# A graph, attention and mixture-of-experts kernel on one core: 125-row loads split in two, the second normalisation rescaled from the first, the routing table computed earlier

## The chip, the cores and the metric

The kernel runs on one core of a Trainium2 chip. The metric is the device time of one execution in microseconds (us), lower being better; with several executions their median is given. The core has TensorE (PE) for matrix products and transposes, VectorE (DVE), ScalarE (ACT), GpSimd (POOL), and SyncE (SP), which here only issues transfers. The transfers of the core run on 16 DMA engines.

## The reference

The input `x` has 1250 rows of 1024 floats, and there is a graph of 40,000 edges (`src`, `dst`) over these rows. In short:

```python
xn = _layernorm(x)                       # no gain, no bias
# graph branch
h = layernorm(xn, ln_in_g, ln_in_b)      # xn is normalised a second time
h = relu(h @ W1 + b1) @ W2 + b2
for i in range(3):
    z = h + segment_sum(h[src], dst)
    z = relu(z @ Wa[i] + ba[i]) @ Wb[i] + bb[i]
    h = h + relu(layernorm(z, ng[i], nb[i]))
delta = relu(h @ Wd1 + bd1) @ Wd2 + bd2
x = x + layernorm(xn + delta, out_g, out_b) + linear_attention(xn)
# 64 experts, the best 8 for each row, weights renormalised to their sum
x = x + experts(_layernorm(x))
```

The layer norm is `(x - mean) / sqrt(var + 1e-5)`. The second normalisation works on rows whose mean is already zero and whose variance is `v / (v + 1e-5)`, where `v` is the variance of the row of `x`.

## The kernel before, in words

The 1250 rows are kept as T = 10 tiles of TP = 125 rows, in two halves of HT = 5 tiles. The program is a row of blocks; at the end of a block all engines meet, and the next block's instructions start only then. The functions in order are `normalise`, `encode` (the two products into h), `attention`, `messages` (the three graph layers), `combine`, `route` (which expert gets which rows) and `experts` (a long loop over 64 experts' weights).

**normalise** (from line 304). SP issues ten loads of an x tile, 125 rows by 4 KB each (line 319), then the column constants, W1, W2 and a first piece of the row constants (lines 320 to 323). DVE does, for one half at a time, `moments` (two `bn_stats` for each tile, line 357, and one `bn_aggr`, line 360), `root` and `apply`. `root` is the helper `inverse_root` (lines 290 to 301): add epsilon, let ACT take the square root (line 410), then the reciprocal and one Newton step on DVE. `apply` (line 375) subtracts the mean and multiplies by the root, in place. PE then transposes the tile in 8 pieces into two PSUM banks (line 401), and ACT copies them out: two wide copies for the plain normalised x (line 419), and eight narrow ones with gain and bias for the twice normalised x (line 424). Four tiles fit in PSUM at once, and a fifth waits for the semaphore `kept`. A tile is transposed twice, once as first normalised and once as normalised again; between the two, DVE runs `moments(1, .)`, `root(1, .)` and `apply(1, .)`, which compute mean and variance of the normalised rows afresh. The order on DVE is written out by hand:

```python
            moments(0, 0)
            root(0, 0, 1)
            apply(0, 0)
            moments(0, 1)
            root(0, 1, 2)
            moments(1, 0)
            root(1, 0, 3)
            apply(1, 0)
            apply(0, 1)
            moments(1, 1)
            root(1, 1, 4)
            apply(1, 1)
```

`turns` (line 313) is the order of PE's and ACT's work: first and second pass of half 0, then first and second pass of half 1. ACT's own order is at lines 429 to 437. The block ends with ACT's last copy of line 424, and `encode` starts.

**The small block after attention** (lines 867 to 892). SP issues one load of the remaining row constants: one row of 6400 floats (25.6 KB) repeated into 125 partitions (line 873). ACT and DVE meanwhile widen the edge counts (lines 879 and 885) and add the identity (line 892). Then comes `messages`: SP issues the loads of Wa and Wb, 768 KB each, in runs of 1 KB (lines 908 and 909), and PE waits for both (line 913) before its first product of line 927. DVE waits for the row constants at line 970; its first use of them is line 977.

**route** (from line 1209). After the last logits, DVE computes the softmax and the eight best experts of each row, and signals `masked` at line 1252. PE then makes the ranks of rows within experts (lines 1325 to 1332) and signals `ranked`. DVE goes on to fill `m.sel`, the selection columns that tell of each row and expert the tile, the row, and the weight in three bf16 parts (lines 1254 to 1276), and after that waits for `ranked` and computes the place of each row and the table of blocks (lines 1278 to 1320), signalling `tabled`. SP waits for `tabled`, writes the table to memory (line 1340), waits, and reads it back in one row (line 1342), waiting again; the block ends then. `experts` starts with an ACT table load (line 1453), one-hot lists on DVE, gathers on POOL.

Of the kernel before, what the change touches and what calls it, by code (L numbers as in the profile page):

```python
# [24 lines left out]
ALU = mybir.AluOpType  # L25
# [6 lines left out]
TP = 125  # L32
T = N // TP
HT = T // 2
DC = D // P
HID, DB = 512, 256
# [4 lines left out]
E, TOPK, F = 64, 8, 768  # L41
# [3 lines left out]
CHUNKS = EDGES // CE  # L45
EP = 16
CG = 2
NGROUP = CHUNKS // CG
GROUPQ = NGROUP // EP
WN = 50  # L50
# [32 lines left out]
ROWLEN = _at  # L83
# [203 lines left out]
def inverse_root(dve, act_ready, act_done, n, var, ve, y, t):  # L287

    dve.tensor_scalar(ve, var, EPS, None, ALU.add).then_inc(act_ready, 1)  # L290
    dve.wait_ge(act_done, n)
    dve.reciprocal(y, y)
    dve.drain()
    dve.tensor_tensor(t, y, y, ALU.mult)
    dve.drain()
    dve.tensor_tensor(t, t, ve, ALU.mult)
    dve.drain()
    dve.tensor_scalar(t, t, -0.5, 1.5, ALU.mult, ALU.add)
    dve.drain()
    dve.tensor_tensor(y, y, t, ALU.mult)  # L300
    dve.drain()

def normalise(nc, m, w, x, cols, rows, w1, w2):

    with ExitStack() as ctx:
# [3 lines left out]
        var_ready, root_done, xn_ready, xh_ready = sem("var_ready"), sem("root_done"), sem("xn_ready"), sem("xh_ready")  # L310
        turned, kept = sem("turned"), sem("kept")

        turns = [(which, t) for half in range(2) for which in range(2) for t in range(half * HT, (half + 1) * HT)]
        block = ctx.enter_context(nc.Block())

        @block.sync
        def _(sp):
            for t in range(T):
                sp.dma_start(m.xt[t][0:TP, :], x[t * TP:(t + 1) * TP, :]).then_inc(x_in[t], 16)
            sp.dma_start(m.cols[:], cols).then_inc(w.cols_in, 16)  # L320
            sp.dma_start(m.w1, w1.rearrange("(c p) n -> p c n", p=P)).then_inc(w.w1_in, 16)
            sp.dma_start(m.w2, w2.rearrange("(c p) n -> p c n", p=P)).then_inc(w.w2_in, 16)
            sp.dma_start(m.rows[0:TP, 0:DB], rows[:, 0:DB].to_broadcast([TP, DB])).then_inc(w.rows_in, 16)
# [23 lines left out]

        @block.vector
        def _(dve):
            def moments(which, half):  # L350

                tiles = range(half * HT, (half + 1) * HT)
                for t in tiles:
                    if which == 0:
                        dve.wait_ge(x_in[t], 16)
                    for i in range(2):
                        nc.vector.bn_stats(m.xstats[0:TP, t, 6 * i:6 * i + 6], m.xt[t][0:TP, 512 * i:512 * i + 512])
                dve.drain()
                for t in tiles:
                    nc.vector.bn_aggr(m.mv[0:TP, which, t, :], m.xstats[0:TP, t, :])  # L360
                dve.drain()

            def root(which, half, n):
                a, b = half * HT, (half + 1) * HT
                inverse_root(nc.vector, var_ready, root_done, n, m.mv[0:TP, which, a:b, 1],
                             m.ve[0:TP, a:b], m.rs[0:TP, a:b], m.nt[0:TP, a:b])
                if which == 0:
                    nc.vector.tensor_copy(m.mr[0:TP, a:b, 0], m.mv[0:TP, 0, a:b, 0])
                    nc.vector.tensor_copy(m.mr[0:TP, a:b, 1], m.rs[0:TP, a:b])

            def apply(which, half):
                for t in range(half * HT, (half + 1) * HT):
                    if which == 1:
                        dve.wait_ge(turned, turns.index((0, t)) + 1)
                    nc.vector.tensor_scalar(m.xt[t][0:TP, :], m.xt[t][0:TP, :], m.mv[0:TP, which, t, 0:1],
                                            m.rs[0:TP, t:t + 1], ALU.subtract, ALU.mult
                                            ).then_inc(xh_ready if which else xn_ready, 1)
                dve.drain()

            moments(0, 0)  # L380
            root(0, 0, 1)
            apply(0, 0)
            moments(0, 1)
            root(0, 1, 2)
            moments(1, 0)
            root(1, 0, 3)
            apply(1, 0)
            apply(0, 1)
            moments(1, 1)
            root(1, 1, 4)  # L390
            apply(1, 1)

        @block.tensor
        def _(pe):
# [10 lines left out]
        @block.scalar  # L405
        def _(act):
            def root(half, which):
                act.wait_ge(var_ready, {(0, 0): 1, (1, 0): 2, (0, 1): 3, (1, 1): 4}[half, which])
                v = slice(half * HT, (half + 1) * HT)
                nc.scalar.activation(m.rs[0:TP, v], m.ve[0:TP, v], ACT.Sqrt).then_inc(root_done, 1)  # L410

# [15 lines left out]
                    a.then_inc(kept, 1)  # L427

            root(0, 0)
            keep(0, 0)  # L430
            root(1, 0)
            root(0, 1)
            act.wait_ge(w.cols_in, 16)
            keep(0, 1)
            keep(1, 0)
            root(1, 1)
            keep(1, 1)

# [126 lines left out]
def attention(nc, m, w, wqkv, rows):  # L566
# [300 lines left out]
    with ExitStack() as ctx:  # L867
# [2 lines left out]

        @block.sync
        def _(sp):
            sp.dma_start(m.rows[0:TP, DB:ROWLEN],
                         rows[:, DB:ROWLEN].to_broadcast([TP, ROWLEN - DB])).then_inc(w.rows_in, 16)

        @block.scalar
        def _(act):
# [17 lines left out]
def messages(nc, m, w, wa, wb):  # L895
    NS = len(SPANS)
    with ExitStack() as ctx:
# [311 lines left out]
def route(nc, m, w, tabd, weights):  # L1209
    with ExitStack() as ctx:  # L1210
# [6 lines left out]
        def per_tile(v):  # L1217
            return v[0:TP, :].unsqueeze(2).to_broadcast([TP, T, E])
# [7 lines left out]
        def _(dve):  # L1226
# [22 lines left out]
            for t in range(T):  # L1249
# [5 lines left out]
            dve.drain()  # L1255
            nc.vector.reciprocal(inv[0:TP, :], topsum[0:TP, :])
            dve.drain()
            nc.vector.tensor_tensor(score, score, m.mask[0:TP, :, :], ALU.mult)
            dve.drain()
            nc.vector.tensor_tensor(score, score, per_tile(inv), ALU.mult)  # L1260

            for t in range(T):
                nc.vector.memset(m.sel[0:TP, t, :, 0], float(t))
            nc.vector.memset(m.sel[0:TP, :, :, 2], 1.0)
            nc.vector.tensor_scalar(m.sel[0:TP, :, :, 1], m.onesf[0:TP, 0:1].unsqueeze(1).to_broadcast([TP, T, E]),
                                    m.pos[0:TP, 0:1], None, ALU.mult)
            dve.drain()
            nc.vector.tensor_copy(m.sel[0:TP, :, :, 3], score)
            dve.drain()
            nc.vector.tensor_tensor(score, score, m.sel[0:TP, :, :, 3], ALU.subtract)  # L1270
            dve.drain()
            nc.vector.tensor_copy(m.sel[0:TP, :, :, 4], score)
            dve.drain()
            nc.vector.tensor_tensor(score, score, m.sel[0:TP, :, :, 4], ALU.subtract)
            dve.drain()
# [28 lines left out]
            for h in range(2):  # L1304
# [13 lines left out]
                nc.vector.tensor_scalar(s, s, float(BMAX - 1), float(P), ALU.min, ALU.mult)  # L1318
                dve.drain()
                nc.vector.tensor_copy(m.tabp[:, h, 1:2], s).then_inc(tabled, 1)  # L1320

        @block.tensor
        def _(pe):
# [388 lines left out]
```

## Time and profile before

| what | value |
| --- | --- |
| median of 3 runs | 4247.37 us (4244.05 to 4252.86) |
| the profiled execution, its own time | 4242.22 us |
| its span | 4240.4 us |
| PE busy | 3908.1 us (92%) |
| DVE busy | 2604.4 us (61%) |
| ACT busy | 1783.9 us (42%) |
| POOL busy | 614.1 us (14%) |
| mean bandwidth of the transfers | 181 GB/s |

The span runs from the first to the last instruction that the profiler recorded. The profiled execution is one of its own, 5.15 us below the median of the runs. Starts of instructions are given in us from the span's start. `L357` is line 357 of the kernel before. PE stands for products and transposes, PEld for the weight loads that overlap them. What stands in square brackets behind an instruction is the idle time of its engine just before it, and what ended it.

### The profile page before, as it was taken

Reading aid. Unit: us, or ns where it says so; the run is one execution under the profiler, and the core shown is the slowest. Engines: PE = TensorE matmul, PEld = TensorE weight load, DVE = VectorE, ACT = ScalarE, POOL = GpSimd, SP = SyncE. Lnnn points to the kernel's source line nnn. Section 1 sums busy time; section 2 is a strip of 40 time slices with the busy share of each in tenths; the row PEclk is TensorE's granted clock in tenths of the full one; section 3 lists DMA queues with packets and bytes.
Section 4 is the critical chain, followed back from the end, with each engine's and each line's share of the span. In section 5 each row is a group of like instructions: output and inputs, shape, how many; then the busy total and the mean of one; then the engine's idle time right before and its main releaser. Section 6 shows DMA issues by size and latency. Waiting matters only on the chain.

```text
span 4240.4 us, 61879 instructions
## 1 busy us (share of the span) xinstructions
PE 3908.1 (92%) x19097; PEld 3104.9 (73%) x19098; DVE 2604.4 (61%) x3887; ACT 1783.9 (42%) x2835; POOL 614.1 (14%) x1116
## 2 busy tenths in 40 slices
PE   3899996888966999999999999999999999999999
PEld 2588885454435878877887888777888888777777
DVE  4477766225666574767457555776556567777673
ACT  3111111011004463656446444665445456666563
POOL 0000000000001221221122221221212222221221
PEclk7999998998987999999999999999999999999999
DMA  2010001003125685778568666888667668888884
GB/s 79 18 31 21 26 28 41 5 0 111 58 83 188 217 285 166 262 258 306 153 204 294 218 218 193 288 291 268 218 218 230 205 223 282 288 290 293 274 288 119
DMA packets 216510, 767.46 MB, mean 181 GB/s; under 512 B 23657, under 2 KB 27105, under 8 KB 216297
## 3 DMA queue, kind: packets, MB, share of 16 engines
q1 hardware_dynamic: 183894, 648.15, 42.5%
q0 software_dynamic: 32544, 118.38, 12.3%
q8 instruction: 41, 0.67, 0.1%
q14 instruction: 31, 0.25, 0.0%
HBM read 699.05 MB, written 67.39 MB: 181 GB/s over the span
## 4 chain that ended last, share of the span: by engine, by line
issue 33%; DMA 17%; PE 9%; POOL 5%; POOLq 4%; ACT 1%; DVE 1%; DVEq 0%; SPq 0%; ACTq 0%
DMA out<-late,idx 15%; PE ps L1394 5%; PE ps L1413 3%; POOL late L1632 2%; DMA late<-in_weights 2%; POOLq L1631 2%; POOL meta L1624 1%; POOL meta L1626 1%; POOLq L1627 1%; POOLq L1623 1%; DVE wlo L1534 1%; POOLq L1652 1%; POOLq L1621 0%; ACT whi L1458 0%; PE ps L1387 0%
## 5 line engine op out<-in xcount | busy, mean ns | idle before, releaser
L1394 PE MATMUL ps<-whi,xT 128*128 128x512 f32 x5136 | 1628.9, 392 | 2.1 <-DVE xT L1550 2.1
L1534 DVE TENSOR_TENSOR wlo<-late,whi 128x1024 fp32r<-128x1024 f32 x1152 | 1350.3, 1221 | 160.0 <-ACT whi L1458 156.9
L1458 ACT ACTIVATE whi<-late 128x1024 fp32r<-128x1024 f32 x1152 | 1152.1, 1059 | 380.8 <-DMA late<-in_weights 199.8
L1394 PEld LDWEIGHTS ps<-whi,xT 128*128 128x128 f32 x5136 | 965.3, 188 | 202.1 <-issue 2.5
L1394 PE MATMUL ps<-wlo,xT 128*128 128x512 f32 x2568 | 1000.6, 390 | 0.0
L1413 PE MATMUL ps<-whi,hxT 128*128 128x512 f32 x2568 | 693.5, 400 | 0.0
L1558 DVE TENSOR_TENSOR late<-ps,late 128x256 f32<-128x256 f32 x321 | 134.7, 422 | 701.9 <-ACT late L1472 655.3
L1394 PEld LDWEIGHTS ps<-wlo,xT 128*128 128x128 f32 x2568 | 483.0, 188 | 97.3
L1413 PEld LDWEIGHTS ps<-whi,hxT 128*128 128x128 f32 x2568 | 468.9, 189 | 87.6
L1472 ACT ACTIVATE late<-ps 128x256 f32<-128x256 f32 x321 | 122.1, 381 | 595.3 <-PE ps L1394 588.5
L1413 PE MATMUL ps<-wlo,hxT 128*128 128x512 f32 x1284 | 347.9, 393 | 0.0
L1413 PEld LDWEIGHTS ps<-wlo,hxT 128*128 128x128 f32 x1284 | 243.5, 190 | 53.3
L1503 ACT ACTIVATE late<-ps,meta 128x512 f32<-128x512 f32 x214 | 134.3, 679 | 224.4 <-PE ps L1413 224.4
L1618 POOL TENSOR_TENSOR wpart<-selc 128x1 f32<-128x1 f32 x109 | 23.6, 217 | 1241.9 <-ACT selc L1468 1227.3
L650 PE MATMUL ps<-unit_high,xhi 128*125 128x256 f32 x640 | 187.1, 292 | 16.5 <-DVE xlo L745 14.9
L1540 DVE TENSOR_TENSOR late<-h,iota 125x1280 bf16 x110 | 163.8, 1489 | 61.8 <-issue 61.8
L1562 DVE TENSOR_TENSOR hxT<-ps,hxT 128x256 fp32r<-128x256 f32 x321 | 134.4, 419 | 97.2 <-ACT hxT L1476 97.2
L1653 POOL DMA_INDIRECT out<-late,idx x107 | 172.0, 1607 | 96.8 <-issue 96.8
L1403 PE MATMUL ps<-ident,late 128*128 128x128 f32 x642 | 125.9, 277 | 65.1 <-DVE late L1558 64.9
L650 PE MATMUL ps<-unit_high,xlo 128*125 128x256 f32 x640 | 180.7, 282 | 0.0
L650 PE MATMUL ps<-unit_low,xhi 128*125 128x256 f32 x640 | 180.7, 282 | 0.0
L1403 PEld LDWEIGHTS ps<-ident,late 128*128 128x128 f32 x642 | 85.2, 140 | 123.4 <-DVE late L1558 89.4
(248 smaller groups left out, 3955.2 us busy)
## 6 DMA issues: line engine op xcount, KB each, us to landing
late<-in_weights SPq DMA_DIRECT2D x1152, 512.0 KB, 5.5
arena<-in_wqkv SPq DMA_DIRECT2D x48, 256.0 KB, 2.7
arena<-in_x POOLq DMA_DIRECT2D x10, 500.0 KB, 8.9
out<-arena SPq DMA_DIRECT2D x10, 500.0 KB
xn<-arena SPq DMA_DIRECT2D x10, 500.0 KB
arena<-in_wout SPq DMA_DIRECT2D x1, 4096.0 KB, 20.6
late<-in_rows SPq DMA_DIRECT2D x1, 3125.0 KB
arena<-in_x SPq DMA_DIRECT2D x6, 500.0 KB
```

Source lines behind the costliest of these rows:

```text
L650: mm = nc.tensor.matmul(m.ps[0:TP, n % KB, 0:UNIT], xs[a][:, c, t * TP:(t + 1) * TP], us[b][i % 2][:, c, :], start=(c == 0 and k == 0), st ...
L1394: mm = nc.tensor.matmul(m.ps[:, i, :], m.xT[a][:, c, :], m.third[i][b][:, c, :], start=(c == 0 and (a, b) == PARTS[0]), stop=(c == DC - 1 ...
L1403: mm = nc.tensor.transpose(turned_at[i][:, s * P:(s + 1) * P], m.ex[:, c * P:(c + 1) * P], m.ident[:])
L1413: mm = nc.tensor.matmul(m.ps[:, 4 + half, :], m.hxT[a][:, c, :], m.down[b][:, c, half * 512:half * 512 + 512], start=(c == 0 and part == 0 ...
L1458: nc.scalar.activation(piece(m.whi, q), m.raw[q % RAW], ACT.Copy).then_inc(hi_done, 1)
L1472: nc.scalar.activation(m.ex[:, i * FT:(i + 1) * FT], m.ps[:, i, 0:FT], ACT.Silu).then_inc(silu_ready, 1)
L1503: nc.scalar.activation(m.yo[:, half * 512:half * 512 + 512], m.ps[:, 4 + half, :], ACT.Copy, scale=m.meta[:, 2, 2:3]).then_inc(y_ready, 1)
L1534: nc.vector.tensor_tensor(piece(m.wlo, q), m.raw[q % RAW], piece(m.whi, q).bitcast(F32), ALU.subtract).then_inc(lo_done, 1)
L1540: nc.vector.tensor_tensor(m.oh[0:TP, :, :], m.place[0:TP, :, bass.ds(e, 1)].to_broadcast([TP, T, P]), m.iota16[0:TP, bass.ds(at, P)].unsqu ...
L1558: nc.vector.tensor_tensor(ex, m.ps[:, i, FT:2 * FT], ex, ALU.mult).then_inc(h_ready, 1)
L1562: nc.vector.tensor_tensor(m.hxT[1][:, 2 * i:2 * i + 2, :], pair(turned_at[i]), m.hxT[0][:, 2 * i:2 * i + 2, :].bitcast(F32), ALU.subtract) ...
L1653: pool.indirect_dma_start(out=out, out_offset=bass.IndirectOffsetOnAxis(ap=m.idx[:, 1:2], axis=0), in_=m.yo, in_offset=None, compute_op=AL ...
```

## The change

There are three parts.

The loads of the ten x tiles and of the row constants behind the attention block are each issued as two transfers, of rows 0 to 111 and of rows 112 to 124 (13 rows). The semaphores that count them wait for the larger sum. The small load of line 323 and all other 125-row transfers stay as they are.

In `normalise` the statistics of the second pass are left out. The variance of the normalised row is taken as `v * r * r` from the first variance `v` and its inverse root `r`; the second pass multiplies by the inverse root of that, and subtracts no mean. The order is now: moments, root, apply and second root of half 0, the same of half 1, then the rescaling of all ten tiles. `turns` runs through all ten tiles of the first pass and then through all ten of the second, and ACT's order follows.

In `route` the lines that fill the selection columns stand behind the lines that make the table. No instruction of that block is added or taken away.

```diff
+EVEN = 112
...
-        turns = [(which, t) for half in range(2) for which in range(2) for t in range(half * HT, (half + 1) * HT)]
+        turns = [(which, t) for which in range(2) for t in range(T)]
...
             for t in range(T):
-                sp.dma_start(m.xt[t][0:TP, :], x[t * TP:(t + 1) * TP, :]).then_inc(x_in[t], 16)
+                for a, b in ((0, EVEN), (EVEN, TP)):
+                    sp.dma_start(m.xt[t][a:b, :], x[t * TP + a:t * TP + b, :]).then_inc(x_in[t], 16)
...
-            def root(which, half, n):
+            def root(half):
                 a, b = half * HT, (half + 1) * HT
-                inverse_root(nc.vector, var_ready, root_done, n, m.mv[0:TP, which, a:b, 1],
+                inverse_root(nc.vector, var_ready, root_done, 2 * half + 1, m.mv[0:TP, 0, a:b, 1],
                              m.ve[0:TP, a:b], m.rs[0:TP, a:b], m.nt[0:TP, a:b])
-                if which == 0:
-                    nc.vector.tensor_copy(m.mr[0:TP, a:b, 0], m.mv[0:TP, 0, a:b, 0])
-                    nc.vector.tensor_copy(m.mr[0:TP, a:b, 1], m.rs[0:TP, a:b])
...
+                nc.vector.tensor_copy(m.mr[0:TP, a:b, 0], m.mv[0:TP, 0, a:b, 0])
+                nc.vector.tensor_copy(m.mr[0:TP, a:b, 1], m.rs[0:TP, a:b])
+                nc.vector.tensor_tensor(m.nt[0:TP, a:b], m.rs[0:TP, a:b], m.rs[0:TP, a:b], ALU.mult)
...
+            def second_root(half):
+
+                a, b = half * HT, (half + 1) * HT
+                nc.vector.tensor_tensor(m.mv[0:TP, 1, a:b, 1], m.mv[0:TP, 0, a:b, 1], m.nt[0:TP, a:b], ALU.mult)
+                dve.drain()
+                inverse_root(nc.vector, var_ready, root_done, 2 * half + 2, m.mv[0:TP, 1, a:b, 1],
+                             m.ve[0:TP, a:b], m.rs[0:TP, a:b], m.nt[0:TP, a:b])
+
+            def rescale(half):
+                for t in range(half * HT, (half + 1) * HT):
+                    dve.wait_ge(turned, turns.index((0, t)) + 1)
+                    nc.vector.tensor_scalar(m.xt[t][0:TP, :], m.xt[t][0:TP, :], m.rs[0:TP, t:t + 1], None,
+                                            ALU.mult).then_inc(xh_ready, 1)
+
+            for half in range(2):
+                moments(half)
+                root(half)
+                apply(half)
+                second_root(half)
+            rescale(0)
+            rescale(1)
...
             root(0, 0)
+            root(0, 1)
             keep(0, 0)
             root(1, 0)
-            root(0, 1)
+            root(1, 1)
+            keep(1, 0)
             act.wait_ge(w.cols_in, 16)
             keep(0, 1)
-            keep(1, 0)
-            root(1, 1)
             keep(1, 1)
...
-            sp.dma_start(m.rows[0:TP, DB:ROWLEN],
-                         rows[:, DB:ROWLEN].to_broadcast([TP, ROWLEN - DB])).then_inc(w.rows_in, 16)
+            for a, b in ((0, EVEN), (EVEN, TP)):
+                sp.dma_start(m.rows[a:b, DB:ROWLEN],
+                             rows[:, DB:ROWLEN].to_broadcast([b - a, ROWLEN - DB])).then_inc(w.rows_in, 16)
...
-            dve.wait_ge(w.rows_in, 32)
+            dve.wait_ge(w.rows_in, 48)
...
-            nc.vector.tensor_scalar(topsum[0:TP, :], topsum[0:TP, :], 1e-20, None, ALU.add)
...
-            nc.vector.tensor_copy(m.sel[0:TP, :, :, 5], score)
-
             dve.wait_ge(ranked, 1)
...
                 nc.vector.tensor_copy(m.tabp[:, h, 1:2], s).then_inc(tabled, 1)
+
+            nc.vector.tensor_scalar(topsum[0:TP, :], topsum[0:TP, :], 1e-20, None, ALU.add)
...
+            nc.vector.tensor_copy(m.sel[0:TP, :, :, 5], score)
```

## Rows read from the trace of the kernel before

**Rows 1.** The page: its first line, and granted TensorE clock in 40 slices.

```profile
span 4240.4 us, 61879 instructions
...
PEclk7999998998987999999999999999999999999999
```

**Rows 2.** Timeline of the first block: start us, us, engine, line, operation, [idle before].

```profile
7.45 1.29 DVE L357 BATCH_NORM_STATS2 arena<-arena 125x6 f32<-125x512 f32 x2 [7.31 <-DMA arena<-in_x]
...
23.47 1.29 DVE L357 BATCH_NORM_STATS2 arena<-arena 125x6 f32<-125x512 f32 x2 [2.71 <-DMA arena<-in_x]
...
25.41 0.17 DVE L290 TENSOR_SCALAR ve<-late 125x5 f32<-125x5 f32 x1
...
27.24 3.70 DVE L375 TENSOR_SCALAR arena<-arena,late,rs 125x1024 f32<-125x1024 f32 x5
...
30.13 1.07 ACT L419 ACTIVATE arena<-ps 128x500 f32<-128x500 f32 x2 [4.30 <-PE ps L401]
...
47.34 1.29 DVE L357 BATCH_NORM_STATS2 arena<-late 125x6 f32<-125x512 f32 x2 [3.37 <-DMA late<-in_x]
...
51.53 6.02 DVE L357 BATCH_NORM_STATS2 arena<-arena 125x6 f32<-125x512 f32 x10
...
60.75 6.45 PE L401 MATMUL ps<-ident,arena 125*128 125x125 f32 x40 [25.23 <-DVE arena L375]
...
85.77 13.97 ACT L424 ACTIVATE arena<-ps,cols 128x125 f32<-128x125 f32 x40 [4.10 <-PE ps L401]
...
100.05 30.37 PE L478 MATMUL ps<-arena 128*128 128x418 f32 x78 [9.39 <-PEq L306]
```

**Rows 3.** Windows; the last three columns: PEclk, DMA share of 16 engines, GB/s.

```profile
5.00:25.00 20.00, 0.00 (x0) 0.00 (x0) 6.61 (x12) 0.00 (x0) 0.00 (x0) 1.00 0.32 128
35.00:40.00 5.00, 0.52 (x5) 0.29 (x3) 1.29 (x2) 1.73 (x4) 0.00 (x0) 0.75 1.05 235
...
1253.00:1258.00 5.00, 0.00 (x0) 0.00 (x0) 4.65 (x33) 0.00 (x0) 0.00 (x0) 0.50 1.02 406
```

**Rows 4.** Line 1337: six loads of 128 rows by 4 KB, one behind another.

```profile
L1337 SPq DMA_DIRECT2D late<-in_weights x6: 369/430/547, 1249.8 to 1252.2; - x6
...
DMA to landing us min/median/max: 3.4/6.1/9.0
```

**Rows 5.** Timeline around the load of the row constants.

```profile
712.75 0.28 SPq L873 DMA_DIRECT2D late<-in_rows  x1
...
719.89 0.39 SPq L909 DMA_DIRECT2D arena<-in_wb  x1
748.03 12.46 PE L927 MATMUL ps<-arena,h 125*128 125x418 f32 x26 [42.15 <-DMA arena<-in_wb]
```

**Rows 6.** Windows of the same stretch; last columns as in rows 3.

```profile
722.00:729.00 7.00, 0.00 (x0) 0.00 (x0) 0.00 (x0) 0.00 (x0) 0.00 (x0) 0.50 1.05 213
730.00:742.00 12.00, 0.00 (x0) 0.00 (x0) 0.00 (x0) 0.00 (x0) 0.00 (x0) 0.50 0.32 137
743.00:747.00 4.00, 0.00 (x0) 0.00 (x0) 0.00 (x0) 0.00 (x0) 0.00 (x0) 0.50 0.34 110
```

**Rows 7.** Timeline of the routing block and the start of the experts.

```profile
1261.46 0.17 DVE L1254 TENSOR_SCALAR sc<-sc 125x10 f32<-125x10 f32 x1
...
1263.57 0.24 PE L1331 MATMUL ps<-late,ones 125*128 125x64 bf16 x1
...
1274.80 1.00 DVE L1280 SCALAR_TENSOR_TENSOR h<-ps,late 125x320 f32<-125x320 f32 x2
...
1284.49 0.15 DVE L1320 CAST tabp<-late 128x1 int32<-128x1 f32 x1
...
1288.41 0.24 SPq L1342 DMA_DIRECT2D tab<-tabd  x1
1290.62 1.28 ACT L1453 ACT_TABLE_LOAD   x1 [38.27 <-PEq L1210]
```

**Rows 8.** Window over the expert loop; columns of busy time PE, PEld, DVE, ACT, POOL.

```profile
1313.00:4200.00 2887.00, 2821.90 (x13973) 2329.69 (x13972) 1856.98 (x2202) 1565.79 (x2307) 587.64 (x1057) 1.00 0.74 245
```

More of the change, by code:

```diff
@@ L349, in _, with moments @@
         def _(dve):
-            def moments(which, half):
+            def moments(half):
                 tiles = range(half * HT, (half + 1) * HT)
                 for t in tiles:
-                    if which == 0:
-                        dve.wait_ge(x_in[t], 16)
+                    dve.wait_ge(x_in[t], 32)
                     for i in range(2):
@@ L359, in moments @@
                 for t in tiles:
-                    nc.vector.bn_aggr(m.mv[0:TP, which, t, :], m.xstats[0:TP, t, :])
+                    nc.vector.bn_aggr(m.mv[0:TP, 0, t, :], m.xstats[0:TP, t, :])
                 dve.drain()
-            def root(which, half, n):
+            def root(half):
                 a, b = half * HT, (half + 1) * HT
-                inverse_root(nc.vector, var_ready, root_done, n, m.mv[0:TP, which, a:b, 1],
+                inverse_root(nc.vector, var_ready, root_done, 2 * half + 1, m.mv[0:TP, 0, a:b, 1],
@@ L366, in root @@
                              m.ve[0:TP, a:b], m.rs[0:TP, a:b], m.nt[0:TP, a:b])
-                if which == 0:
-                    nc.vector.tensor_copy(m.mr[0:TP, a:b, 0], m.mv[0:TP, 0, a:b, 0])
-                    nc.vector.tensor_copy(m.mr[0:TP, a:b, 1], m.rs[0:TP, a:b])
-            def apply(which, half):
+                nc.vector.tensor_copy(m.mr[0:TP, a:b, 0], m.mv[0:TP, 0, a:b, 0])
+                nc.vector.tensor_copy(m.mr[0:TP, a:b, 1], m.rs[0:TP, a:b])
+                nc.vector.tensor_tensor(m.nt[0:TP, a:b], m.rs[0:TP, a:b], m.rs[0:TP, a:b], ALU.mult)
@@ L372, in apply @@
+            def apply(half):
                 for t in range(half * HT, (half + 1) * HT):
[L373 to L377, printed above, removed]
-                dve.drain()
@@ L380, in _ @@
[L380 to L391, printed above, removed]
+                    nc.vector.tensor_scalar(m.xt[t][0:TP, :], m.xt[t][0:TP, :], m.mv[0:TP, 0, t, 0:1],
+                                            m.rs[0:TP, t:t + 1], ALU.subtract, ALU.mult).then_inc(xn_ready, 1)
@@ L407, in root @@
             def root(half, which):
-                act.wait_ge(var_ready, {(0, 0): 1, (1, 0): 2, (0, 1): 3, (1, 1): 4}[half, which])
+                act.wait_ge(var_ready, 2 * half + which + 1)
                 v = slice(half * HT, (half + 1) * HT)
@@ L1253, in _ @@
                 dve.drain()
-            nc.vector.tensor_scalar(topsum[0:TP, :], topsum[0:TP, :], 1e-20, None, ALU.add)
[L1255 to L1275, printed above, removed]
-            nc.vector.tensor_copy(m.sel[0:TP, :, :, 5], score)
             dve.wait_ge(ranked, 1)
@@ L1320, in _ @@
                 nc.vector.tensor_copy(m.tabp[:, h, 1:2], s).then_inc(tabled, 1)
+            nc.vector.tensor_scalar(topsum[0:TP, :], topsum[0:TP, :], 1e-20, None, ALU.add)
+            dve.drain()
+            nc.vector.reciprocal(inv[0:TP, :], topsum[0:TP, :])
+            dve.drain()
+            nc.vector.tensor_tensor(score, score, m.mask[0:TP, :, :], ALU.mult)
+            dve.drain()
+            nc.vector.tensor_tensor(score, score, per_tile(inv), ALU.mult)
+            for t in range(T):
+                nc.vector.memset(m.sel[0:TP, t, :, 0], float(t))
+            nc.vector.memset(m.sel[0:TP, :, :, 2], 1.0)
+            nc.vector.tensor_scalar(m.sel[0:TP, :, :, 1], m.onesf[0:TP, 0:1].unsqueeze(1).to_broadcast([TP, T, E]),
+                                    m.pos[0:TP, 0:1], None, ALU.mult)
+            dve.drain()
+            nc.vector.tensor_copy(m.sel[0:TP, :, :, 3], score)
+            dve.drain()
+            nc.vector.tensor_tensor(score, score, m.sel[0:TP, :, :, 3], ALU.subtract)
+            dve.drain()
+            nc.vector.tensor_copy(m.sel[0:TP, :, :, 4], score)
+            dve.drain()
+            nc.vector.tensor_tensor(score, score, m.sel[0:TP, :, :, 4], ALU.subtract)
+            dve.drain()
+            nc.vector.tensor_copy(m.sel[0:TP, :, :, 5], score)
         @block.tensor
```

## The prediction

> **What bounds the kernel now.** I read the slices of the page first [rows 1]: the clock row dips to 7 or 8 in slice 1 and at places in slices 7 to 13, and those dips are where TensorE stood still; they are the places where a change ahead of the expert loop can be worth something. Over the expert loop TensorE is busy 2821.90 of 2887.00 us [rows 8], and the change touches nothing there. So each stage ahead of it counts in full, if it is shortened at its own end.
>
> In the first block, the timeline says what ends when [rows 2]. VectorE idles for each x tile: the first is there at 7.45, the fifth at 23.47, the tenth only at 47.34. The windows show why [rows 3]: with 125-row loads in flight the DMA share is 0.32 and the rate 128 GB/s, as 5 of 16 engines would give (0.31), while loads of 128 rows run at share 1.02 and 406 GB/s. After 47.34 the second statistics (6.02 us for five tiles) and a chain of roots follow, and ACT closes the block with 40 copies in 13.97 us, ending at 99.74; encode starts at 100.05 [rows 2].
>
> Behind attention, the row constants are issued at 712.75, and PE starts at 748.03 after 42.15 us of idleness that a load of Wb ended, itself issued at 719.89 [rows 5]. From 730 to 742 the share is 0.32 again: five engines still carry the row constants. From 743 to 747 these five carry their own part of Wa and Wb (110 GB/s), which stood behind [rows 6].
>
> In route, the table's last step on VectorE starts at 1284.49, SP reads the table back at 1288.41, and the experts start at 1290.62 [rows 7]. SP's round trip is the end of that block; the selection columns, from 1261.46 to 1274.80, stand ahead of it.
>
> **Part 1, the x loads.** 112 divides by 16, so I expect 7 rows on each engine and one more on 13 of them. That rests on the two rates of rows 3. The Trainium skill, "DMA: Bandwidth & Descriptors", section on why a DMA increments its semaphore by 16, says that a transfer uses the largest number of engines up to 16 that divides its outermost size: 5 for 125, 16 for 112, 13 for 13. The trace agrees for 125 (share 0.32) and 128 (1.02); no row shows 112 or 13.
>
> A tile of 512,000 bytes at 406 GB/s takes 1.26 us, and VectorE needs 1.29 us for its statistics [rows 2, 3]. Before, the first tile came at 7.45, of which 4.0 us were its transfer (the spacing of the tiles, 16.02 / 4) and 0.8 SP's start; the rest, 2.6, stays. So the first tile lands at 0.8 + 2.6 + 1.3 = 4.7, the fifth at 9.9. SP's twenty issues cost at most 0.43 us each (median of rows 4), 8.6 together, and keep ahead of the data. Bounds: the slowest rate seen with many engines busy, 235 GB/s [rows 3], gives 2.2 us a tile and the fifth at 14.4; the fastest is the 406. I take 406, since rows 4 is six like loads in a row.
>
> **Part 2, the order in the first block.** I rebuild the chain with durations of rows 2. Fifth tile 9.9; statistics 1.29 and aggregation (25.41 - 24.76 = 0.65): 11.8. Root: 25.41 to 27.24 is 1.83, plus 0.1 for the added multiply: 13.8. Apply five tiles, 3.70: 17.5. Second root, a multiply (0.25) and the root without its two copies (1.67): 19.4. Second half: all tiles are there by 16.4, so statistics cost 6.02, aggregation 0.65, root 1.93, apply 3.70: 31.7. Its second root is handed to ACT 0.45 later, and ACT goes on at 32.4. Before that ACT had to take root(0,1) ahead of its copies, and so frees PSUM only from 18.2 on; that hides under VectorE's second half, as five tiles by 1.07 us are done by 23.6.
>
> From 32.4 ACT is the end: five tiles of wide copies, 5 x 1.07 = 5.35, then ten tiles of narrow copies, 2 x 13.97 = 27.94, then 0.3 for the block's end: 66.0. PE can be late: it stands idle from about 22 to 29 and then turns five tiles at 6.45 us [rows 2], the first of the second pass after them; I add 0.7. The ten rescalings (0.74 each, from 3.70 / 5) run from 33.9 to 41.3 under ACT. W1 and W2 (2.6 MB, at worst 235 GB/s, 11 us) have until 66. So encode starts at 66.7 in place of 100.05: **-33.3**. Bounds: slow loads cost 4.5 of it (-28.8); without the 0.7 and with an earlier first tile (1 us) it is -35.
>
> **Part 3, the row constants.** 125 x 25.6 KB = 3.2 MB at 406 GB/s take 7.9 us. They are issued at 712.75, and 3.4 - 1.3 = 2.1 us are the fixed part of a landing [rows 4]: done at 722.8. Wa and Wb go on 16 engines already. The five late engines did their part of it in 4.5 us after 743 [rows 6], so 727.3 is the earliest end; but in 722 to 729 the other eleven, which nobody held up, needed the whole time at a share of 1.05, that is to 729.5. I take 730 for PE's start: **-18.0**. Bounds: -20.7 (727.3), and, if sixteen readers of one 25.6 KB row reach only 235 GB/s, 13.6 + 4.5 us give 733: -15. The later wait for all row constants has tens of us to spare, since VectorE uses them only after PE's products. What is late next is Wb itself, behind Wa.
>
> **Part 4, the table earlier.** No instruction goes. VectorE now waits for `ranked`, which comes at 1263.57 + 0.24 = 1263.8 [rows 7], so 2.4 us of VectorE's cover are lost. Then the table takes 1274.80 to 1284.64, 9.8 us: signalled at 1273.7. SP's write and read back need 1290.62 - 1284.64 = 6.0 us: 1279.7. The selection columns need 1274.80 - 1261.46 = 13.3 us and end at 1287.0; with 0.3 for the block's end, 1287.3 against 1290.6: **-3.3**. The bound has moved from SP to VectorE. Within the 13.3 some stalls lie that need not come again (-5), or the stall may fall into both parts (-1).
>
> **Sum.** -33.3 - 18.0 - 3.3 = -54.6. The profiled execution took 4242.22 us with a span of 4240.4: it becomes 4187.6. The median of the runs shown, 4247.37, is 5.15 above it; 4247.4 - 54.6 = 4192.8. I say **4192**. The bounds of the terms give gains of 45 to 61; with 5 us for which run is the median, 4181 to 4206.
>
> **Rivals.**
>
> Loads stay narrow. If the new pieces ran on few engines too, the last tile would come at 47.3 as before. Statistics, 0.65, 1.93, 3.70 and 0.45 lead to 55.4, then 5.35 + 27.94 + 0.3: encode at 89.0, a gain of 11.1 from the statistics left out alone; nothing in part 3; 3.3 in route. That is 4233. For it: no row shows 112. Against it: share 0.32 beside 1.02 fits a divisor. 6%.
>
> Transfers pay their fixed time one after another. Each half tile would cost 3.4 us [rows 4], 6.8 a tile, the tenth at 70; the chain behind it ends at 112, 12 us later than before, part 3 gains 15, route 3.3: -6, 4241. The same page of the Trainium skill, under its rules for bandwidth, says of two transfers to disjoint partition halves not to bother, and that under 64 KB one pays mostly overhead; a 13-row piece is 53 KB. By that rule this rival is favoured. Rows 4 speak against: six loads landed in 9.0 us. 4%.
>
> Slower: the clock. Place: the expert loop, whose granted clock is 1.00 [rows 8]. The clock also has a level of half that (0.50, 1.2 GHz, in rows 6), and with 54 us less rest ahead of it the loop might be granted less. Each 0.01 of the mean costs 29 us; from a mean of 0.98 on, the gain is gone, and at 0.97 (-0.03, +87) the time is 4280. Against it: the loop has run 2887 us at 1.00 with PE at 98%, and the clock fell only where PE rested (0.75 in 35 to 40, 0.50 at 730 [rows 3, 6]). 2%.
>
> A mixed case, x tiles fast and the broadcast slow or stalled, or the reverse, lands between 4206 and 4225: 5%.
>
> **How the numbers follow.** My forecast has 83%, of which some nine in ten lie in 4181 to 4206, so the range holds about 78 to 80% with what the mixed case adds at its edge. A measurement can tell about 0.2%, 8.5 us. Faster: forecast, narrow and mixed, 0.94; the rival at 4241 is within 0.2%: 0.04; slower: the clock, 0.02.
>
> **What would show it.** Right: a DMA share near 1 from 4 to 16 us; the fifth tile's statistics near 10; ACT's line 424 as one stretch of 28 us; encode's first product near 67. The share near 1 for some 8 us behind the load of the row constants, and PE's first product of messages 17 us after that load's issue instead of 35. SP's read back ended well before VectorE's last selection column, and the experts' table load 3 us nearer to line 1331's product. Wrong: a tile spacing of 2 us or more, PE's line 401 as the releaser of ACT throughout the second pass, Wb landing later than 15 us after its issue, or a mean clock below 0.99 in the expert loop.

## The result and the profile after

The changed kernel took 4195.57 us, median of 4 runs (4193.64 to 4201.59), against 4246.26 us (4244.05 to 4252.86, 4 runs) before: a difference of the medians of 50.7 us. The ratio on record is 0.9886, with a 95% interval of 0.9873 to 0.9899, which is a gain of 43 to 54 us. The forecast was 4192, within 4181 to 4206.

The span of the profiled execution went from 4240.4 to 4191.8 us. Cut at the points where blocks or their first products start, the two profiles compare so:

| stretch | before | after | difference | forecast |
| --- | --- | --- | --- | --- |
| start to encode's first product | 100.05 | 69.47 | -30.6 | -33.3 |
| encode and attention, to the row constants' issue | 612.7 | 611.5 | -1.2 | 0 |
| that issue to the first product of messages | 35.28 | 21.88 | -13.4 | -18.0 |
| messages | 226.7 | 228.5 | +1.8 | 0 |
| combine | 275.1 | 278.8 | +3.8 | 0 |
| route, to the experts' table load | 40.80 | 37.57 | -3.2 | -3.3 |
| experts to the end | 2949.8 | 2944.0 | -5.8 | 0 |

The timeline of the first block after the change (start us, us, engine, line, operation, idle before) answers to [rows 2]. Lines have moved by a few: 358 is `bn_stats`, 426 and 431 are ACT's wide and narrow copies.

```profile
5.30 1.29 DVE L358 BATCH_NORM_STATS2 arena<-arena 125x6 f32<-125x512 f32 x2 [5.17 <-DMA arena<-in_x]
...
12.00 1.29 DVE L358 BATCH_NORM_STATS2 arena<-arena 125x6 f32<-125x512 f32 x2 [0.79 <-DMA arena<-in_x]
...
14.06 1.29 DVE L358 BATCH_NORM_STATS2 arena<-arena 125x6 f32<-125x512 f32 x2 [0.78 <-DMA arena<-in_x]
...
36.56 4.89 ACT L426 ACTIVATE arena<-ps 128x500 f32<-128x500 f32 x10
...
41.24 27.93 ACT L431 ACTIVATE arena<-ps,cols 128x125 f32<-128x125 f32 x80
...
69.47 5.71 PE L485 MATMUL ps<-arena 128*128 128x418 f32 x10 [9.36 <-PEq L307]
```

VectorE still idles ahead of each of the first five tiles, but tiles now come about 2.06 us apart in place of 4.0 (only the first two are 2.64 us apart). From 36.56 on ACT never rests: it is the end of the block, as the chain said. The windows (last three columns: granted clock, DMA share of 16 engines, GB/s) show the loads of x, then the stretch around the row constants, then the expert loop; they answer to [rows 3, 6, 8].

```profile
3.00:16.00 13.00, 0.00 (x0) 0.00 (x0) 6.93 (x15) 0.00 (x0) 1.05 (x5) 1.00 1.03 259
682.00:691.00 9.00, 0.00 (x0) 0.00 (x0) 4.88 (x14) 4.78 (x5) 0.00 (x0) 0.50 1.01 265
...
694.00:698.00 4.00, 0.00 (x0) 0.00 (x0) 0.00 (x0) 0.00 (x0) 0.00 (x0) 0.50 0.61 54
698.00:702.00 4.00, 0.00 (x0) 0.00 (x0) 0.00 (x0) 0.00 (x0) 0.00 (x0) 0.50 1.03 323
1270.00:4172.00 2902.00, 2837.50 (x14064) 2341.96 (x14063) 1858.11 (x2207) 1568.94 (x2312) 591.81 (x1060) 1.00 0.74 244
```

The share has risen from 0.32 to 1.03, which is what 16 engines occupied all the time would give; but the rate is 259 GB/s where [rows 3] have 406 at the same share. Occupied and fast are two things here. Both figures count a packet (what one engine moves at a time, for x one row) whole in the window in which it starts, so a share can pass 1. The timeline behind attention answers to [rows 5]:

```profile
680.97 0.77 SPq L881 DMA_DIRECT2D late<-in_rows  x2
...
687.80 0.54 SPq L917 DMA_DIRECT2D arena<-in_wb  x1
702.85 42.49 PE L935 MATMUL ps<-arena,h 125*128 125x418 f32 x113 [28.73 <-DMA arena<-in_wb]
```

And that of route answers to [rows 7]:

```profile
1210.23 2.81 SPq L1345 DMA_DIRECT2D late<-in_weights  x6
...
1224.29 0.24 PE L1339 MATMUL ps<-late,ones 125*128 125x64 bf16 x1
1224.57 0.89 DVE L1264 SCALAR_TENSOR_TENSOR h<-ps,late 125x320 f32<-125x320 f32 x2 [2.49 <-PE ps L1339]
...
1238.17 0.24 SPq L1350 DMA_DIRECT2D tab<-tabd  x1
...
1246.31 1.23 DVE L1328 CAST h<-arena 125x640 bf16<-125x640 f32 x1
1247.80 1.28 ACT L1461 ACT_TABLE_LOAD   x1 [35.03 <-PEq L1218]
```

VectorE waits 2.49 us for the ranks, which it did not before. SP's read back is issued at 1238.17, 9.6 us ahead of the experts' table load; the last selection column on VectorE is now what ends the block.

### The profile page after: what moved, and what is told of

It is laid out like the page before. It is cut to its first block, busy times and chain, and to the rows that moved or that the text cites. A ratio compares the mean times of both kernels' runs of the same rounds, so it can differ in the third digit from the quotient of the medians.

```text
span 4191.8 us, 61860 instructions
## 1 busy us (share of the span) xinstructions
PE 3903.0 (93%) x19097; PEld 3097.8 (74%) x19098; DVE 2589.1 (62%) x3861; ACT 1784.3 (43%) x2835; POOL 615.5 (15%) x1116
## 4 chain that ended last, share of the span: by engine, by line
issue 41%; DMA 18%; POOL 6%; POOLq 5%
DMA out<-late,idx 18%; POOL late L1640 3%; POOLq L1639 2%; POOL meta L1632 2%; POOL meta L1634 1%; POOLq L1635 1%; POOLq L1631 1%; POOLq L1660 1%; POOLq L1629 1%; POOL meta L1628 0%; POOLq L1653 0%; POOLq L1658 0%; POOLq L1663 0%; POOLq L1656 0%; POOL wpart L1626 0%
```

## The experiments

A short stretch of a profile repeats well, a whole run does not: the experts' stretch of the same code came out between 2944 and 2956 us. So the parts are compared by the stretches of their profiles, and two kernels that differ by more were timed five times each. The other eight have one run each. The four with one part of the change took 4220.88, 4241.63, 4231.25 and 4241.03 us, where the kernel before took 4238.31 beside them; the four that vary the changed kernel took 4200.68 (x as 128 rows), 4211.97 (pieces sorted), 4190.42 (Wa and Wb first) and 4199.40 (row constants as 128 rows). Two of these last four shortened their own stretch by 4 and 5.5 us and were yet above the changed kernel's 4195.57, because their experts took 2956 us where its profile has 2944.

**Each part alone.** The first four kernels are the kernel before with one part of the change each.

x loads in two pieces, old order:

```diff
-                sp.dma_start(m.xt[t][0:TP, :], x[t * TP:(t + 1) * TP, :]).then_inc(x_in[t], 16)
+                for a, b in ((0, EVEN), (EVEN, TP)):
+                    sp.dma_start(m.xt[t][a:b, :], x[t * TP + a:t * TP + b, :]).then_inc(x_in[t], 16)
...
-                        dve.wait_ge(x_in[t], 16)
+                        dve.wait_ge(x_in[t], 32)
```

> The kernel before with part 1 of the change alone: x tiles as 112 and 13 rows, the order of the first block and everything else as before. In the changed kernel tiles came 2.05 us apart. If the parts act as the prediction's chain says, then with that spacing the tenth tile is there at about 24 us, the first block runs in the old order behind it (11.25 us from the second statistics to the first narrow copy, 22.99 to the next group of narrow copies, 13.97 for these) and encode starts at 76 to 77 us in place of 100.05: most of the gain of 30.6 us is the loads. Rival, the order is the larger part: encode later than 85 us. All other stages as before, within 1 us, or they show what such a stage varies by from run to run: messages 226.7 us, combine 275.1, experts from table load to end 2949.8.

```profile
21.35 1.29 DVE L359 BATCH_NORM_STATS2 arena<-arena 125x6 f32<-125x512 f32 x2
22.55 4.83 DVE L359 BATCH_NORM_STATS2 arena<-late 125x6 f32<-125x512 f32 x8
...
30.28 6.02 DVE L359 BATCH_NORM_STATS2 arena<-arena 125x6 f32<-125x512 f32 x10
...
78.80 21.49 PE L480 MATMUL ps<-arena 128*128 128x418 f32 x56 [8.89 <-PEq L307]
```

Encode started at 78.80 us, so the loads alone are worth 21.2 of the 30.6. The expectation was 2.2 us too early. It let the chain start from the tenth tile, but no tile was waited for any more: VectorE had applied the first half only at 21.3, the statistics of the other five tiles took their 6 us after that, and the second statistics started at 30.28 where the expectation's terms leave about 28. Messages took 228.2, combine 277.5, experts 2946.5: in stages that this kernel does not touch, so the +1.8 and +3.8 of the table above are no effect of the change; it is the profile of before that is short there.

The new order and the second root from the first variance, with 125-row loads; the edit is the normalise part of the change without the loads:

```diff
+            for half in range(2):
+                moments(half)
+                root(half)
+                apply(half)
+                second_root(half)
+            rescale(0)
+            rescale(1)
```

> The kernel before with part 2 alone: second root from the first variance and the new order, loads of 125 rows as before, the table where it was. The tenth tile lands at 47.3 us as before; from the second half's added epsilon the changed kernel needed 39.15 us to encode, so encode starts at 88.4 us: gain 11.6. Together with part 1 alone (about 23.5) that is more than the 30.6 of both, since each then hides part of the other. Rival, the order has no worth of its own as long as the loads are slow: encode at 98 us or later.

```profile
48.35 1.29 DVE L357 BATCH_NORM_STATS2 arena<-late 125x6 f32<-125x512 f32 x2 [3.80 <-DMA late<-in_x]
...
89.59 10.68 PE L484 MATMUL ps<-arena 128*128 128x418 f32 x25 [9.36 <-PEq L307]
```

Encode started at 89.59 us, gain 10.5 us. The tenth tile was at 48.35 in this run, 1 us later than before, which is nearly all that was missing from the 11.6 expected. Parts 1 and 2 alone make 31.7, together 30.6. They are nearly additive, where some 35 had been expected for the two alone, since each shortens another piece of the chain. The whole run was not faster than its kernel before (4241.63 against 4238.31, one run each), as its experts took 2956.4; 10 us in one stretch don't show in one run.

The row constants in two pieces:

```diff
-            sp.dma_start(m.rows[0:TP, DB:ROWLEN],
-                         rows[:, DB:ROWLEN].to_broadcast([TP, ROWLEN - DB])).then_inc(w.rows_in, 16)
+            for a, b in ((0, EVEN), (EVEN, TP)):
+                sp.dma_start(m.rows[a:b, DB:ROWLEN],
+                             rows[:, DB:ROWLEN].to_broadcast([b - a, ROWLEN - DB])).then_inc(w.rows_in, 16)
...
-            dve.wait_ge(w.rows_in, 32)
+            dve.wait_ge(w.rows_in, 48)
```

> The kernel before with part 3 alone: the row constants behind attention as 112 and 13 rows. From their issue to PE's first product of messages 35.28 us before, 21.9 in the changed kernel; if that is due to the split alone it is 21.9 here, and encode starts at 100.0 as before. If instead the earlier time or another state of the queue had part in it, the stretch lies elsewhere between 22 and 35.

```profile
712.20 0.78 SPq L875 DMA_DIRECT2D late<-in_rows  x2
...
734.05 6.20 PE L929 MATMUL ps<-arena,h 125*128 125x418 f32 x9 [28.71 <-DMA arena<-in_wb]
```

21.85 us from issue to first product, as in the changed kernel. The split accounts for all of it.

The table ahead of the selection columns:

```diff
                 nc.vector.tensor_copy(m.tabp[:, h, 1:2], s).then_inc(tabled, 1)
+
+            nc.vector.tensor_scalar(topsum[0:TP, :], topsum[0:TP, :], 1e-20, None, ALU.add)
...
+            nc.vector.tensor_copy(m.sel[0:TP, :, :, 5], score)
```

> The kernel before with part 4 alone: the table ahead of the selection columns. From the block's first weight load to the experts' table load 40.80 us before, 37.57 in the changed kernel: 37.5 here. The stages ahead of it as before. The experts from their table load to the end took 2949.8 us before and 2944.0 in the changed kernel; theory: that is variation between executions and no effect of the change, so it lies anywhere in 2943 to 2952 in all of these runs. Rival: an earlier table makes the expert loop shorter, then it is about 2944 here and about 2950 in the three runs without it.

```profile
1253.67 2.79 SPq L1337 DMA_DIRECT2D late<-in_weights  x6
...
1280.77 0.24 SPq L1342 DMA_DIRECT2D tab<-tabd  x1
1290.93 1.28 ACT L1453 ACT_TABLE_LOAD   x1 [34.72 <-PEq L1210]
```

From the first weight load to the table load 37.26 us, 3.5 less than before. The experts took 2948.3 us with the table early, and 2946.5, 2956.4 and 2948.4 in the three runs without. The 2956.4 lies outside the 2943 to 2952 that was expected, so this stretch varies by more than was thought; but it goes with no part of the change, and the rival falls.

**Why 259 and not 406 GB/s.** x tiles 0 to 8 of the changed kernel as one transfer of 128 rows:

```diff
-                for a, b in ((0, EVEN), (EVEN, TP)):
-                    sp.dma_start(m.xt[t][a:b, :], x[t * TP + a:t * TP + b, :]).then_inc(x_in[t], 16)
+                pieces = ((0, P),) if (t + 1) * TP + P - TP <= N else ((0, EVEN), (EVEN, TP))
+                for a, b in pieces:
+                    sp.dma_start(m.xt[t][a:b, :], x[t * TP + a:t * TP + b, :]).then_inc(x_in[t], 32 // len(pieces))
```

> The changed kernel with x tiles 0 to 8 loaded as one transfer of 128 rows (three rows of the next tile land in partitions 125 to 127 and are not used); the last tile stays at 112 and 13. In the changed kernel tiles came 2.05 us apart at 259 GB/s with a DMA share of 1.03, so all engines were occupied but slow. 
```profile
4.45 2.56 DVE L359 BATCH_NORM_STATS2 arena<-arena 125x6 f32<-125x512 f32 x4 [4.31 <-DMA arena<-in_x]
7.33 3.87 DVE L359 BATCH_NORM_STATS2 arena<-arena 125x6 f32<-125x512 f32 x6 [0.32 <-DMA arena<-in_x]
```

```profile
4.00:8.00 4.00, 0.00 (x0) 0.00 (x0) 3.23 (x6) 0.00 (x0) 0.06 (x1) 1.00 1.01 409
8.00:12.00 4.00, 0.00 (x0) 0.00 (x0) 3.83 (x12) 0.00 (x0) 0.00 (x0) 1.00 1.03 413
```

```profile
65.53 4.76 PE L486 MATMUL ps<-arena 128*128 128x418 f32 x8 [9.36 <-PEq L307]
```

The first and the last fence are the timeline, the second the windows. VectorE's statistics run nearly without a gap, five tiles are done by 11.2, the rate is 409 to 413 GB/s at the same share, and encode starts at 65.5. More bytes arrive in less time, so neither the start of a program nor reads of x are slow.

The small pieces could still be at fault, so they were moved behind the large ones:

```diff
-            for t in range(T):
-                for a, b in ((0, EVEN), (EVEN, TP)):
+            for a, b in ((0, EVEN), (EVEN, TP)):
+                for t in range(T):
```

> The changed kernel with the ten 112-row pieces issued first and the ten 13-row pieces after them. VectorE must wait for the small pieces, so its time says nothing; what counts is the rate while only 112-row pieces move, from about 4 to 18 us. Theory, ports: 112 rows alone come to 253 GB/s by the same working. Rival, the 13-row pieces are what slows the pairs (a small transfer's fixed time): then the 112-row pieces alone run at about 400 GB/s and are done by 14 us.

The windows while only 112-row pieces move, and those in which the 13-row pieces follow:

```profile
8.00:12.00 4.00, 0.00 (x0) 0.00 (x0) 0.00 (x0) 0.00 (x0) 0.00 (x0) 1.00 1.03 246
12.00:16.00 4.00, 0.00 (x0) 0.00 (x0) 0.00 (x0) 0.00 (x0) 0.00 (x0) 1.00 1.02 249
16.00:20.00 4.00, 0.00 (x0) 0.00 (x0) 0.00 (x0) 0.00 (x0) 0.00 (x0) 1.00 1.04 253
20.00:24.00 4.00, 0.00 (x0) 0.00 (x0) 1.02 (x2) 0.00 (x0) 0.00 (x0) 1.00 1.11 129
```

Alone, the 112-row pieces run at 246 to 253 GB/s. The small pieces are not the brake on the large ones. But they are slow themselves: once they move, the rate falls to 129 GB/s at a share of 1.11, and from 21 to 26 us to 92, the first packets of W1 among them.

The share times 16 engines, divided by the rate, gives the time of one packet, and the trace's records of single packets, which the views above don't print, have it directly. A row of x (4 KB) takes 0.16 us on one engine in the loads of 125 rows and in those of 128, 0.27 us in the 112-row pieces, and 0.62 to 0.75 us in the 13-row pieces when these move behind them: about four times 0.16.

**What stands behind what, after attention.** Loads of Wa and Wb ahead of the row constants:

```diff
+            sp.dma_start(m.wab[:, 0:LAYERS * BC, :], wa.rearrange("l (c p) n -> p (l c) n", p=P)).then_inc(w.wab_in, 16)
+            sp.dma_start(m.wab[:, LAYERS * BC:, :], wb.rearrange("l (c p) n -> p (l c) n", p=P)).then_inc(w.wab_in, 16)
             for a, b in ((0, EVEN), (EVEN, TP)):
                 sp.dma_start(m.rows[a:b, DB:ROWLEN],
...
-            sp.dma_start(m.wab[:, 0:LAYERS * BC, :], wa.rearrange("l (c p) n -> p (l c) n", p=P)).then_inc(w_in, 16)
-            sp.dma_start(m.wab[:, LAYERS * BC:, :], wb.rearrange("l (c p) n -> p (l c) n", p=P)).then_inc(w_in, 16)
...
-            pe.wait_ge(w_in, 32)
+            pe.wait_ge(w.wab_in, 32)
```

> The changed kernel with the loads of Wa and Wb issued in the block behind attention, ahead of the row constants. In the changed kernel Wb landed 15 us after its issue, and PE started 21.9 us after the row constants' issue. Theory: row constants (3.2 MB, 10 us at the rate of 112 rows) and Wa and Wb (1.6 MB in runs of 1 KB) share the engines, and whichever comes second waits; put first, Wa and Wb land within 10 us, so PE starts 7 to 10 us after the block's start, 12 to 15 us earlier than in the changed kernel, and the row constants still come before VectorE needs them. Rival, the runs of 1 KB are slow by themselves (the stretch from 694 to 697 us moved 14 to 53 GB/s): then they take 14 us here too and PE starts at 14 to 15 us, 7 us earlier.

```profile
682.12 0.39 SPq L881 DMA_DIRECT2D arena<-in_wa  x1
...
682.56 0.54 SPq L882 DMA_DIRECT2D arena<-in_wb  x1
...
689.85 5.67 PE L933 MATMUL ps<-arena,h 125*128 125x418 f32 x10 [13.09 <-DMA arena<-in_wb]
```

7.7 us from the block's start to PE's first product, 14.2 less than in the changed kernel. The runs of 1 KB are not slow by themselves: both loads landed within 7.7 us. VectorE's work in the block ends 6.1 us after its start, so hardly more than 1 us is left here.

The row constants as one transfer of 128 rows, still ahead of Wa and Wb:

```diff
-            for a, b in ((0, EVEN), (EVEN, TP)):
-                sp.dma_start(m.rows[a:b, DB:ROWLEN],
-                             rows[:, DB:ROWLEN].to_broadcast([b - a, ROWLEN - DB])).then_inc(w.rows_in, 16)
+            sp.dma_start(m.rows[:, DB:ROWLEN],
+                         rows[:, DB:ROWLEN].to_broadcast([P, ROWLEN - DB])).then_inc(w.rows_in, 32)
```

> The changed kernel with the row constants as one transfer of 128 rows, still ahead of Wa and Wb. The prediction had PE start 17.3 us after this load's issue; the changed kernel took 21.9. If its error is the transfer rate of 112-row pieces alone (3.2 MB at about 250 in place of 406 GB/s, 5 us), the stretch is 17 to 18 us here. If the runs of 1 KB of Wa and Wb behind it, or sixteen engines reading one row, cost as well, it stays above 19.

```profile
683.00:692.00 9.00, 0.00 (x0) 0.00 (x0) 4.81 (x14) 4.71 (x5) 0.00 (x0) 0.50 0.86 338
693.00:697.00 4.00, 0.00 (x0) 0.00 (x0) 0.00 (x0) 0.00 (x0) 0.00 (x0) 0.50 1.04 346
```

PE started at 698.25, 16.4 us after the issue at 681.89. That is 1 us better than the prediction's 17.3 and below the 17 to 18 that the rate of the 112-row pieces alone would have left, so cutting the load into 112 and 13 rows accounts for all of its error in part 3. The row constants reach 338 GB/s at share 0.86 here, not 406.

The nearly empty stretch of the changed kernel (54 GB/s from 694 to 698) is gone too, and the packet records say what it was: the 13-row piece. Its thirteen packets of 25.6 KB started between 692.6 and 693.4 and took 2.7 to 3.9 us each, up to four times the 0.95 of most such packets in the load of 125 rows; the windows count them where they start. The few 1 KB packets of Wa and Wb that started from 694 to 697 took 0.23 us on average, against 0.05 from 698 on. Here all thirteen packets read the same row of memory, in the first block each reads its own, and the factor comes near four in both: that speaks for the side where the data are written.

**Better than both kernels.** x and row constants as 128 rows and Wa and Wb first. The edits are those shown above, with the row constants as one transfer behind Wa and Wb.

> The changed kernel with all of it: x tiles as 128 rows, row constants as one transfer of 128 rows, Wa and Wb ahead of them. If both theories hold, encode starts 4 us earlier and messages another 12 to 15: 16 to 19 us in all against the changed kernel, 4177 to 4180 us where that had 4195.6, or a ratio to the kernel before of 0.984 to 0.985. If neither helps, 4195. If the runs of 1 KB are slow by themselves, about 4185.

4177.19 us, median of 5 runs (4173.47 to 4184.70), ratio to the kernel before 0.9841 (0.9827 to 0.9855). The timeline:

```profile
65.24 5.21 PE L487 MATMUL ps<-arena 128*128 128x418 f32 x7 [9.36 <-PEq L308]
...
677.28 0.38 SPq L882 DMA_DIRECT2D arena<-in_wa  x1
...
684.36 6.00 PE L933 MATMUL ps<-arena,h 125*128 125x418 f32 x11 [13.94 <-DMA arena<-in_wb]
```

Encode started at 65.2 and messages 7.1 us after the block's start, as expected.

Then ACT's 28 us at the end of the first block, halved with VectorE's help:

```diff
+            dve.wait_ge(w.cols_in, 16)
+            for t in range(T):
+                k = turns.index((1, t))
+                dve.wait_ge(turned, k + 1)
+                for c in range(DC // 2, DC):
+                    a = nc.vector.tensor_scalar(m.h0T[:, c, t * TP:(t + 1) * TP],
+                                                m.ps[:, 2 * (k % 4) + 1, (c % 4) * TP:(c % 4 + 1) * TP],
+                                                col(m, "g", c), col(m, "b", c), ALU.mult, ALU.add)
+                a.then_inc(kept_low, 1)
...
+                if k - 4 >= T:
+                    pe.wait_ge(kept_low, k - 4 - T + 1)
...
-                        for c in range(DC):
+                        for c in range(DC // 2):
```

> The kernel of all three loads' edits, in which VectorE takes four of each tile's eight narrow copies (with gain and bias) after its rescaling. If ACT's 28 us of narrow copies are the end of the first block, as the chain says, halving them takes 14 us: encode starts at 51 to 52 us in place of 65.2, and the time is 4163 against 4177 for the kernel without it, a ratio to the kernel before of 0.981. Rival, PE's transposes at the lower clock (1.9 us a tile) become the end: then 10 x 1.9 = 19 us in place of 28 and encode starts at 56 to 57.

4164.22 us, median of 5 runs (4161.38 to 4171.57), ratio 0.9814 (0.9801 to 0.9828). The timeline:

```profile
40.18 12.71 DVE L406 TENSOR_SCALAR arena<-ps,cols 128x125 f32<-128x125 f32 x40
...
44.97 7.04 ACT L444 ACTIVATE arena<-ps,cols 128x125 f32<-128x125 f32 x20 [0.17 <-PE ps L421]
...
53.21 3.12 PE L498 MATMUL ps<-arena 128*128 128x418 f32 x4 [4.18 <-PEq L308]
```

Encode starts at 53.21, 12.0 us earlier than without, and 1.2 to 2.2 us later than expected. ACT is done at 52.01; the end is VectorE now, whose 40 copies follow its rescaling and run from 40.18 to 52.89. The rival's 56 to 57 did not come, but its condition did not hold either, as the windows (the last three columns as above) show:

```profile
41.00:45.00 4.00, 3.32 (x18) 3.32 (x19) 4.00 (x14) 3.12 (x10) 0.00 (x0) 0.63 0.02 6
45.00:49.00 4.00, 3.81 (x32) 3.41 (x30) 4.00 (x14) 4.00 (x12) 0.00 (x0) 0.95 0.00 0
```

The granted clock was 0.63 from 41 to 45 us and 0.95 from 45 to 49, where the kernel without this edit had 0.50 from 45 to 56. What transposes at 1.9 us a tile throughout would have cost here was not tested.

## Why the prediction was right

**The stages and their ends.** All of the gain lies in the three stretches named, and in each what the prediction put last was last: ACT in the first block, Wb behind attention, VectorE's selection columns in route. Each part alone gave its share in its own stretch. The three stretches gained 47.2 us in the profiles where 54.6 were forecast; the time was only 3.6 us off, because the medians lie 50.7 apart and the forecast started from a median before that was 1.1 higher. That closeness is in part the luck of which runs are compared. Two of the prediction's own signs of being wrong appeared: tiles 2 us or more apart (2.06), and, just so, Wb landing later than 15 us after its issue (15.05).

**Part 1** was right in kind and mis-sized. "Loads of 128 rows run at share 1.02 and 406 GB/s" was carried over to 112 rows. The pieces did spread over 16 engines (share 1.03), but at 259 GB/s: 2.06 us a tile, near the slow bound of 2.2 and not the 1.3 that was taken. The fifth tile came at 14.06 and not 9.9: 4.2 us. The term that was mis-sized is the choice "I take 406, since rows 4 is six like loads in a row": they were not alike, 128 rows against 112. With 128 rows the time came as forecast, encode at 65.5 where 66.7 was written.

**Part 2** was right to 1.4 us: from the fifth tile to encode 55.4 us where the chain had 56.8. The 0.7 added for PE was not needed, and the wide copies took 4.89 and not 5.35.

**Part 3** had the same error a second time: 265 GB/s in place of 406 for the large piece, and a small piece whose last packets took up to 3.9 us. PE started 21.9 us after the issue in place of 17.3, a gain of 13.4 that lies outside the part's own bounds of 15 to 20.7; with 128 rows it is 16.4. The prediction had taken the piece of 13 rows as costing nothing beyond its bytes.

**Part 4**: 3.2 measured, 3.3 forecast, 2.49 us of wait for the ranks where 2.4 were worked out. **What was costed at nothing** changed by 1.4 us in all, in stages whose lengths vary more than that from run to run.

**The rivals.** Narrow loads: no, share 1.03. Fixed times in series: no; the tiles came 2.06 us apart and not 6.8, and the share is 1.03 from 3 to 16 us. The Trainium skill's advice against it ("DMA: Bandwidth & Descriptors", rules for kernel authors) is half borne out: two pieces beat one transfer of 125 rows by far, but one of 128 rows beats both, and to use one 128-partition transfer is what the same row of that page says. The mixed case: no; x and row constants were both slow, at 259 and 265 GB/s, and within the slow bounds only for x. The clock: 1.00 over the expert loop as before.

## What to carry to other kernels

Look at the row count of every load that something waits for: share of the engines and rate together tell whether it is narrow (0.32, 128 GB/s for 125 rows), crowded (1.03, 259 GB/s for 112 and 13) or full (1.01, 409 GB/s for 128), and three unused rows can be cheaper than an exact shape. Where several loads are issued together, issue first the one that is waited for first: putting the awaited ones first gave 14 us here. When a chain of one engine closes a block (28 us of ACT), look which other engine has nothing to do there.

## What the runs showed that I had not expected

A full DMA share with 60% of the rate: 112 rows of 4 KB move at 246 to 253 GB/s, 128 rows at 409 to 413. A packet takes 0.27 us in the one and 0.16 in the other, and in a piece of 13 neighbouring rows about 0.69.

The experts' stretch of the same instructions took from 2944 to 2956 us in the twelve profiles. A single run therefore can't show an edit worth 10 us. The profile of that same run can, in the edit's own stretch: the route stretch was 40.7 to 41.2 us in four kernels with the old order and 37.3 to 37.6 in eight with the new one, and a tenth tile of 125 rows came at 47.3 to 48.4 us.
